# Filling far scratch rows from 64 partitions, and moving the addition of epsilon in the closing layer norm from VectorE to GpSimd

## The edit

The far rows of an expert are filled by a DMA of 64 partitions with four rows (5136 bytes) from each, where it was 128 partitions with two rows (2568 bytes); even experts read partitions 0 to 63, odd ones 64 to 127. The bytes are the same. In the closing stage DVE's two small operations per batch (variance plus eps, minus the mean) are left out; POOL adds eps from a constant tile, uses the mean itself, and swaps the subtraction, for which c_all is negated once by DVE ahead of the experts.

```diff
-    vector=dict(e_xTv=1, e_meta=2, e_hid=3, e_eov=1, s_hid=2, y_acc=7, y_fin=1),
-    gpsimd=dict(y_sum=1, y_rs=3),
+    vector=dict(e_xTv=1, e_meta=2, e_hid=3, e_eov=1, s_hid=2, y_acc=5, y_fin=1),
+    gpsimd=dict(y_sum=1, y_rs=4),
...
-            for at, j0, j1, done in ((0, 0, WIDE, st_x), (WR, WIDE, CAPT, st_far)):
-                for e in range(NE):
-                    first = 1 + e * CAP + at
-                    sp.dma_start(x_rows[first:first + (j1 - j0) * P].rearrange("(p j) c -> p j c", p=P),
-                                 blank[:, j0:j1]).then_inc(done, 16)
+            for e in range(NE):
+                sp.dma_start(x_rows[1 + e * CAP:1 + e * CAP + WR].rearrange("(p j) c -> p j c", p=P),
+                             blank[:, 0:WIDE]).then_inc(st_x, 16)
+            for e in range(NE):
+                half = e % 2 * (P // 2)
+                sp.dma_start(x_rows[1 + e * CAP + WR:1 + (e + 1) * CAP].rearrange("(p j) c -> p j c", p=P // 2),
+                             blank[half:half + P // 2, 0:WIDE]).then_inc(st_far, 16)
...
+            pool.memset(eps2[:], EPS)
...
             phase_b_over(pool)
+            pool.wait_ge(c_neg, 1)
...
                 need(pool, "y_acc", b)
+                pool.tensor_tensor(c_ve[:, cols], c_mv[:, cols, 1], eps2[:], ALU.add).then_inc(S["y_rs"], 1)
+                need(pool, "y_rs", b, 1)
                 pool.tensor_tensor(c_rs[:, cols], c_ve[:, cols], neghalf[:], ALU.pow).then_inc(S["y_rs"], 1)
-                need(pool, "y_rs", b, 1)
-                pool.tensor_tensor(c_nb[:, cols], c_nm[:, cols], c_rs[:, cols], ALU.mult).then_inc(S["y_rs"], 1)
                 need(pool, "y_rs", b, 2)
-                pool.tensor_tensor(c_nc[:, cols], c_nb[:, cols], c_all[:, cols], ALU.subtract).then_inc(S["y_rs"], 1)
+                pool.tensor_tensor(c_nb[:, cols], c_mv[:, cols, 0], c_rs[:, cols], ALU.mult).then_inc(S["y_rs"], 1)
+                need(pool, "y_rs", b, 3)
+                pool.tensor_tensor(c_nc[:, cols], c_all[:, cols], c_nb[:, cols], ALU.subtract).then_inc(S["y_rs"], 1)
...
-                v.tensor_scalar(ve, mv[:, :, 1], EPS, None, ALU.add).then_inc(S[item], 1)
+                if ve is not None:
+                    v.tensor_scalar(ve, mv[:, :, 1], EPS, None, ALU.add).then_inc(S[item], 1)
...
             phase_a_over(dve)
+            need(dve, "a_br", NB - 1)
+            v.tensor_scalar(c_all[:], c_all[:], -1.0, None, ALU.mult).then_inc(c_neg, 1)
...
-                moments(("y_acc", b), 1, lambda t: c[:, t], c_st[b % 2], c_mv[:, cols, :], c_ve[:, cols], c_nm[:, cols])
+                moments(("y_acc", b), 1, lambda t: c[:, t], c_st[b % 2], c_mv[:, cols, :], None)
```

More of the change, by code:

```diff
@@ L121, in build @@
         tick_sp, tick_pool, tick_dve, tick_act, tick_pe = (sem("tick_" + n) for n in "sp pool dve act pe".split())
+        c_neg = sem("c_neg")
         cnt_ps, cnt_sb, xg_clear = sem("cnt_ps"), sem("cnt_sb"), sem("xg_clear")
@@ L134, in build @@
         neghalf = sb("neghalf", [P, TPB])
+        eps2 = sb("eps2", [P, TPB])
         wsu = sb("wsu", [P, KD, 2 * FS])
@@ L231, in build @@
         c_mv = sbb("c_mv", [P, NT // P, 2])
-        c_ve, c_nm, c_rs, c_nb, c_nc = (sbb(n, [P, NT // P]) for n in "c_ve c_nm c_rs c_nb c_nc".split())
+        c_ve, c_rs, c_nb, c_nc = (sbb(n, [P, NT // P]) for n in "c_ve c_rs c_nb c_nc".split())
         pb.close()
```

## The computation

```python
x = x + _layernorm(_L0_attn_ref(_layernorm(x), ...))      # Mamba-2 block: projection, convolution, chunked scan, gate, RMS norm
x = x + _layernorm(_L0_ffn_ref(_layernorm(x), ...))       # experts and shared expert

def _layernorm(x, axis=-1, eps=1e-05):
    m = jnp.mean(x, axis=axis, keepdims=True)
    v = jnp.var(x, axis=axis, keepdims=True)
    return (x - m) / jnp.sqrt(v + eps)

# in _L0_ffn_ref: C = 768 rows for each of E = 64 experts
valid = pos < C
buf = jnp.zeros((E, C, D)).at[se, pos_c].add(jnp.where(valid[:, None], x[st], 0))
g = jnp.einsum('ecd,efd->ecf', buf, w_gate)
u = jnp.einsum('ecd,efd->ecf', buf, w_up)
eo = jnp.einsum('ecf,edf->ecd', silu(g) * u, w_down)
y = zeros.at[st].add(eo[se, pos_c] * weight)
return y + _shared_swiglu(hidden_states, sh_gate, sh_up, sh_down)
```

## The kernel as it stood

| | before |
|---|---|
| median of 3 runs | 1141.92 us (1139.74 to 1142.72) |
| the profiled execution | 1150.65 us, span in the profile 1148.9 us |
| PE busy | 1067.2 us (93%) |
| DVE busy | 633.5 us (55%) |
| ACT busy | 566.5 us (49%) |
| POOL busy | 712.7 us (62%) |
| DMA, busy tenths in 40 slices | 9999999993222223334969998996897998997655 |
| GB/s in the first ten slices | 328 396 383 385 355 303 297 303 305 117 |
| wide fill, x64 | 642.0 KB each, 19.3 us from issue to landing |
| far fill, x64 | 321.0 KB each |

### Profiler output for the unedited kernel

One profiled execution on the slowest core, in us unless ns is written; L12 is line 12 of the kernel. 1 busy time (PEld: TensorE's weight loads), 2 busy tenths in 40 slices (PEclk: granted clock), 3 DMA queues, 4 the chain that ended last, 5 costly groups with the idle time before them and its releaser, 6 DMA issues.

```text
span 1148.9 us, 22794 instructions
## 1 busy us (share of the span) xinstructions
PE 1067.2 (93%) x5889; PEld 818.9 (71%) x5890; DVE 633.5 (55%) x1846; ACT 566.5 (49%) x1263; POOL 712.7 (62%) x634
## 2 busy tenths in 40 slices
PE   6999999499999999898999999999999999999981
PEld 5788888388888877785666666666666667666761
DVE  4788999499999973313333443332333343433297
ACT  5987888288888855322323333332332233332143
POOL 3223268278888787770736876764583875765586
PEclk9999999799999998998999999999999999999895
DMA  9999999993222223334969998996897998997655
GB/s 328 396 383 385 355 303 297 303 305 117 87 76 84 79 87 119 129 127 133 216 132 196 221 217 205 209 229 134 190 178 178 202 235 187 204 219 119 129 170 178
DMA packets 145765, 230.90 MB, mean 201 GB/s; under 512 B 16032, under 2 KB 114464, under 8 KB 145568
## 3 DMA queue, kind: packets, MB, share of 16 engines
q1 hardware_dynamic: 103872, 168.88, 46.3%
q0 software_dynamic: 41824, 61.21, 27.5%
HBM read 91.58 MB, written 138.44 MB: 200 GB/s over the span
## 4 chain that ended last, share of the span: by engine, by line
PE 68%; SPq 16%; DVE 4%; issue 4%; POOL 3%; DMA 2%; ACT 2%; DVEq 0%; POOLq 0%; ACTq 0%
PE bank L681 47%; SPq L382 16%; PE bank L977 8%; PE bank L684 6%; PE bank L982 6%; DMA x_rows<-we_all 1%; POOL x_rows L553 1%; PE bank L698 1%; DVE c_st L1328 1%; POOL c_rs L667 0%; PE bank L703 0%; DVE cacc L1625 0%; DVE fin L1634 0%; DVE acc L1352 0%; DMA yb<-y_rows 0%
## 5 line engine op out<-in xcount | busy, mean ns | idle before, releaser
L624 POOL DMA_INDIRECT y_rows<-eo,rowid x220 | 341.0, 1550 | 207.2 <-issue 94.8
L681 PE MATMUL bank<-xgT,we_all 128*128 128x384 f32 (+1 forms) x1104 | 299.5, 426 | 4.0 <-DVE xgT L1567 3.1
L553 POOL DMA_INDIRECT x_rows<-hx,slot_i x192 | 199.9, 1041 | 74.7 <-issue 53.9
L681 PEld LDWEIGHTS bank<-xgT,we_all 128*128 128x128 f32 x1104 | 176.6, 188 | 94.4 <-issue 8.4
L681 PE MATMUL bank<-xT,win 128*128 128x256 f32 x640 | 152.9, 387 | 0.1
L1576 DVE TENSOR_TENSOR hid<-sg,bank 128x512 f32<-128x512 f32 x64 | 44.0, 688 | 176.7 <-PE bank L681 176.7
L681 PEld LDWEIGHTS bank<-xT,win 128*128 128x128 f32 x640 | 119.0, 194 | 15.4 <-issue 0.8
L1279 ACT ACTIVATE eo<-bank,wrow 128x256 f32<-128x256 f32 x128 | 53.8, 471 | 135.6 <-PE bank L982 114.3
L1352 DVE SCALAR_TENSOR_TENSOR acc<-bank,convp,acc 128x253 f32<-128x253 f32 (+2 forms) x288 | 116.1, 471 | 3.8 <-ACT acc L1111 3.8
L977 PE MATMUL bank<-we_all,hid 128*128 128x256 f32 x440 | 106.3, 381 | 2.0 <-DVE eo L1597 2.0
L977 PEld LDWEIGHTS bank<-we_all,hid 128*128 128x128 f32 x440 | 83.9, 191 | 28.1 <-issue 2.4
(11 more groups left out here) (203 smaller groups left out, 1770.5 us busy)
## 6 DMA issues: line engine op xcount, KB each, us to landing
x_rows<-we_all SPq DMA_DIRECT2D x64, 642.0 KB, 19.3
xg<-x_rows SPq DMA_DIRECT2D x64, 481.5 KB
we_all<-in_we SPq DMA_DIRECT2D x64, 368.0 KB
x_rows<-we_all SPq DMA_DIRECT2D x64, 321.0 KB
y_rows<-we_all SPq DMA_DIRECT2D x2, 4864.0 KB, 36.4
we_all<-in_we SPq DMA_DIRECT2D x64, 128.0 KB
yb<-y_rows SPq DMA_DIRECT2D x32, 256.0 KB, 3.3
we<-in_we SPq DMA_DIRECT2D x128, 48.0 KB
```

The costliest lines, as they stand in the source:

```text
L553: pool.indirect_dma_start(x_rows, bass.IndirectOffsetOnAxis(ap=slot_i[f % HRING][:, k:k + 1], axis=0), hx[f % HRING][:, k // TOPK, :], Non ...
L624: pool.indirect_dma_start(y_rows[par], bass.IndirectOffsetOnAxis(ap=idx[:, j:j + 1], axis=0), src[:, j, :], None, bounds_check=YROWS - 1, ...
L681: return nc.tensor.matmul(out, lhsT, rhs, start=first, stop=last)
```

## Expected

The prediction took saturated DMA engines to bound the early far fill and POOL's own chain the closing stage. It summed 1141.9 - 15 (fill) + 3 (closing stage) = 1130 us, range 1121 to 1170.

## On the chip

Run time went up by 0.66%.

| | before | after |
|---|---|---|
| median | 1140.21 us (1136.26 to 1142.72, 8 runs) | 1147.32 us (1145.77 to 1149.48, 8 runs) |
| ratio | | 1.0066, 95% interval 1.0055 to 1.0076 |
| the profiled execution | 1150.65 us (span 1148.9) | 1146.60 us (span 1144.9) |

The kernel became slower by 7.1 us. The two profiles say the opposite, and that is the first thing to see: the profiled execution of before took 8 us more than the slowest of its timed runs, while the one of after lies among its own. So the two traces can't be subtracted as they stand.

What follows compares the result with a forecast made beforehand.

Steps and rivals of the forecast that it cites:

- the two places: Early far fill of x_rows, bound by the DMA engines, -15 us; closing stage, paced by POOL's chain, +3 us.
- the larger term, the fill: Early far fill: ends 14 to 17 us sooner, PE gets back 14 to 15 us, everything behind shifts by -15 us.
- If run length sets the rate: Early far fill: 5136-byte runs from 64 partitions move 21.0 MB at 386 GB/s, not 309: 54 us instead of 68.
- its strongest way to be wrong: Far fill: 64 partitions feed the engines at only about 220 GB/s, 96 us instead of 68, total about 1172; no separate chance.
- the price in a batch: Closing stage, batch of 3.02 us: POOL gains an operation, 0.2 us plus 0.08 hand-over, and loses a 0.17 wait.
- the +3: Closing stage over some 13 batches: +1 to +6 us, taken as +3, with POOL's short operations possibly held up by DVE.

## Review

### Why the prediction was wrong

The prediction was 1130 us, 10 us or more of gain; the change measured +7.1 us. It named the two places where the change acts and had the sign of the larger term, the fill, wrong.

**What the fill could give back was read from one execution that ran unlike the others.** The prediction took POOL's wait for the far rows as 20.3 us and PE's stand behind it as 15.3 us, with a far rate of 309 GB/s. In a second profile of the same kernel, at 1138.7 us, the far rows move at 354 GB/s, POOL waits 7.0 us and PE stands 2.0 us. On another chip, in a kernel with the unchanged fill, the rate was 313 GB/s, the wait 14.8 us and the stand 9.8 us, in an execution close to its median. So even a fill without any cost would have given back about 2 us on the one chip and 10 on the other, not 15. The sign was visible beforehand: the profiled execution took 1150.65 us, where the timed ones took 1139.74 to 1142.72. What makes the rate differ between chips or executions is open.

**"If run length sets the rate" was the step that failed.** The wide rows (5136-byte runs from 128 partitions) go at 405 GB/s and the far rows of before (2568-byte runs from 128 partitions) at 354; the prediction put that difference down to the runs alone and gave the longer runs from 64 partitions the wide rate. With the fill changed alone they went at 264 GB/s with a DMA share of only 0.89, POOL's wait grew from 7.0 to 12.4 us and PE's stand from 2.0 to 7.5, and the kernel took 1143.6 us against 1138.2: +5.4 us, the larger part of the loss. With all far DMAs reading partitions 0 to 63 the rate was 193 GB/s and the kernel took 1170.9 us, +32.7. Packets and bytes are the same in these two, so here the partitions read set the rate. By the Trainium skill, "SBUF — State Buffer", section "Door 1: The DMA port swizzle", partitions 0 to 63 reach 8 of the 16 DMA ports, about 218 GB/s at most. The 193 GB/s agree. The Trainium skill, "SBUF — State Buffer", section "Can I just issue two DMAs to hit both halves?", gives two concurrent DMAs on the two halves only 6% over one. Here 64 DMAs queued with alternating halves gave 264 against 193, 37% more, and the measurement decides, though it stays under the rate of 128 partitions. Whether the gap from 354 to 264 GB/s comes from the partitions alone, or in part from there being 64 runs in a DMA instead of 128, no run separates. The prediction had the halves as its strongest way to be wrong, at about 1172 us; that is where the fill from one half alone came out, and with alternating halves the loss was 5.4 us.

**In the closing stage the direction and the size of the term were right, and the price in a batch was not.** The prediction said that POOL's own chain sets the pace there, 3.02 us for a batch, that taking DVE's addition away frees little, and +1 to +6 us in all, taken as +3. With the closing stage changed alone the kernel took 1142.1 us against 1138.2, +3.9 us, and a batch 3.48 us where nothing else disturbs it. The mis-sized item was the price of POOL's new addition. It was put at 0.28 us less a wait of 0.17, which is 0.11 for a batch where 0.46 was measured; the rest of the +3 stood for hold-ups by DVE that were named and not worked out. (At 0.46 us in each of 13 batches the stage would lose 6 us; not every batch runs undisturbed.) The addition takes 0.65 us and 0.08 of hand-over, as it starts while DVE's fin (the addition of the residual) is at work, and 0.20 us when DVE is idle. Before, DVE's small addition sat out POOL's sum of the y rows (0.65 us instead of 0.17) and fin came only behind it. Now fin stands ready itself and is shown from 0.04 us after the start of that sum to 0.55 us after its end, so it seems to do most of its work behind the sum, and POOL's addition ends just after fin, 0.06 us later. Beside DVE's statistics, which read one tile, POOL's multiplication of two columns keeps its 0.20 us. The Trainium skill, "SBUF — State Buffer", section "Who interferes with whom", has it that a VectorE operation with two SBUF inputs contends with a GpSimd operation that reads SBUF. The 0.65 us beside fin and the 0.20 beside the statistics agree. That it is this port, and not something else that the two engines share, was not tested apart from the durations. With the addition, and so eps, left out altogether a batch took 2.89 us: of the 0.73 us some 0.6 were saved, as the power behind it grew from 1.03 to 1.15 us. The kernel took 1143.9 us against 1144.6 (ratio 0.9984 to 1.0002): even without the addition, the new order of the closing stage gained at most 0.2%.

**The range** of 1121 to 1170 us held 1147.3, at the price of its width: it reaches from a clear gain to a clear loss, though not to its own strongest rival at 1172, and it says nothing for the mechanism that the measured time lies in it. The chance of 0.52 on faster rested on the failed step.

The main cause of the outcome: the far fill from 64 partitions moves at 264 GB/s instead of 354 and holds up POOL's scatters and PE behind them, +5.4 us when changed alone; POOL's extra operation per batch, held up by DVE, costs +3.9 us when changed alone. The whole change measured +7.1 us (6.3 to 8.7), less than the 9.3 of the two and within their intervals; in its trace the closing stage begins 5.2 us later and takes 2.6 us longer than in the trace of before at 1138.7 us.

### What to carry to other kernels

Hold the profiled execution's own time against the timed ones before building a sum on its waits; a stall in a stretch that saturates the DMA engines can be mostly that one execution's, or that chip's (20.3, 14.8 and 7.0 us here for the same fill). A DMA with longer runs from half of the partitions can be slower than one with shorter runs from all of them (264 against 354 GB/s): what it reads from counts as well as how long its runs are. Where POOL paces a loop, price an operation of two columns by what DVE is doing when it arrives: 0.20 us alone or beside the statistics, 0.65 us behind an addition of two 128x512 tiles.

### What was not expected of the hardware

- DMAs queued with alternating halves of the partitions moved 264 GB/s, between the 193 of one half and the 354 to 405 of all partitions, and the DMA engines showed a busy share of 0.89 although the queue issued one after the other (0.85 with one half, 1.03 with 128 partitions).
- The same 128-partition fill of 2568-byte runs showed 309, 354, 356 and 313 GB/s in four profiles of kernels that have it, and the median of the unchanged kernel was 1138.2 us on one chip and 1144.6 on another.
- A VectorE addition of 128x512 from SBUF that took 0.68 us is shown with 1.77 us when it begins 0.04 us after POOL's sum of two such tiles; it ends 0.55 us after that sum.
- POOL's power of two columns took 0.72 us alone and 1.03 to 1.15 us beside one or two such additions.
